# RWKV-6 attention with a gated FFN, 16 batch rows on one core: the low half of x from VectorE instead of GpSimd, and another order of the steps

## The chip, the cores and the metric

The kernel runs on one core of a Trainium2 chip. The metric is the device time of one execution in microseconds (us), the median of several executions. The profile is of one execution, and its span runs from the first instruction to the last. Engines: PE is TensorE, DVE is VectorE, ACT is ScalarE, POOL is GpSimd, SP is SyncE, which here only issues DMAs.

## What is computed

For each of 16 batch rows (512 tokens of 256 channels) a layer norm is followed by an RWKV-6 attention and by an FFN whose output gates it. Cut from the reference:

```python
xn = _layernorm(x, axis=-1)
# attention on xn
delta = shifted - x                              # x is xn here
xp = jnp.tanh((x + delta * mu0) @ W_x0.T)        # 5 parts of rank 32
mus = einsum('blnr,hnr->blnh', xp, W_x2) + x_bias
r, k, v, g = ((x + delta * mu_i) @ W_i.T for each i)
w = jnp.tanh((x + delta * mu_w) @ W_w1.T) @ W_w2.T + b_w2
S = jnp.exp(-jnp.exp(w_t))[..., None] * S + kv   # scan over the tokens
o = layernorm per head(o) * gn_weight + gn_bias
s = (o * silu(g)) @ W_o.T
# FFN on xn, with binarized weights: the sign times a mean absolute value
h = gelu(einsum('bsd,hd->bsh', xn, bw1) + b1)
out = x + s * silu(einsum('bsh,dh->bsd', h, bw2) + b2)
```

## The kernel before

One batch row at a time is the unit of work. Every step (a small function such as `mix` or `level`) works on one batch row and belongs to one engine. Each engine has its own written list of steps: `first()` for the beginning, `body(A, F, K)` for a hardware loop of 13 turns (`Fori(2, B - 1)`), `last()` for the end. Within a turn A is the newest batch row, F the one before it, K the oldest, so that three batch rows overlap. An engine runs its list strictly in order, and between engines only semaphores order the work. Nothing is scheduled at run time: a step that stands behind a waiting step waits too.

The FFN's first product needs xn as two f16 halves. `x_transpose` (PE) puts xn transposed into PSUM (`hid_ps`); ACT copies it to `xnT` (f32, `x_out`) and to `xh` (f16, `x_high`); `x_low` then makes `xl` = xn - `xh`. Only when `xl` is there may `ffn1` of that batch row begin, which overwrites `hid_ps`.

The scan over tokens is done by six levels per batch row. For level l: `expand` (ACT, writes `Rx`), `level` (PE, writes `back_ps`), `select` (DVE, COPY_PREDICATED into `PT`), `r_step` (DVE) and `k_step` (POOL), both in place on `RK`. `level` l waits for `select` and `k_step` of level l-1.

The five mixes of the next batch row run in between: `mus` o (PE, into `front_ps`), `mix` o (DVE, writes `yt`), `mix_sum` o (POOL, writes `yy`), then a projection (`w_rank`, `r_proj`, `k_proj`, `v_proj`, `g_proj` on PE). `k_proj` waits for `mix` 3. It does so because it overwrites half of the `front_ps` that `mix` 3 reads.

The layer norm begins with `ln_stats_step` on DVE: it waits for the DMA of the batch row's x, makes four BN_STATS and four BN_AGGR, and ends with a four-element add per partition, `var_eps`. Then come `ln_power` (POOL), `ln_offset` (DVE) and `ln_apply` (ACT).

```python
def ln_stats_step(n, p, _):
    dve.wait_ge(x_loaded, 16 * n)
...
def k_proj(n, p, _):
    pe.wait_ge(yt_ready, NMU * p + 4)
```

SP's list per turn is `load_x` A, `load_residual` K, `stack` A, `store` K. `stack` issues 16 small DMAs that copy `xph` and `xpl` into `xps`. So the load of the next batch row's x is issued only after the 16 DMAs of `stack` and after the `store`.

In `last()`, `keep_busy` fills PE's waits with matmuls whose result is not used.

Of the kernel before, what the change touches and what calls it, by code (L numbers as in the profile page):

```python
# [5 lines left out]
ALU = mybir.AluOpType  # L6
# [11 lines left out]
def rwkv6_gated_ffn(nc, x, mu0, wx0, wx2, x_bias, wr, ww1, ww2, b_w2, wk, wv, wg, bonus,  # L18
# [44 lines left out]
    with ExitStack() as ctx:  # L63
# [271 lines left out]
        def _(sp):  # L335
# [34 lines left out]
            def first():  # L370
                do(load_residual, ROW0)
                do(load_x, ROW1)
                do(stack, ROW0)
                do(stack, ROW1)
                do(load_x, ROW2)
                do(store, ROW0)
                do(stack, ROW2)
# [17 lines left out]
        def _(act):  # L395
# [164 lines left out]
            def first():  # L560
                do(ln_apply, ROW0)
                do(sign_in, ROW0)
                do(x_out, ROW0)
                do(abs_in, ROW0)
                do(x_high, ROW0)
                do(y0_high, ROW0)
                do(sign_out, ROW0)
# [6 lines left out]
                do(gelu, ROW0, 3)  # L574
                do(gelu, ROW0, 4)
                do(w_tanh, ROW0)
                do(gelu, ROW0, 5)
                do(decay, ROW0)
                do(r_out, ROW0)
                do(gelu, ROW0, 6)  # L580
                do(k_out, ROW0)
                do(gelu, ROW0, 7)
                do(ln_apply, ROW1)
                do(expand, ROW0, 0)
# [3 lines left out]
                do(expand, ROW0, 1)  # L588
                do(g_tanh, ROW0)
                do(y0_high, ROW1)  # L590
                do(z_out, ROW0)
                do(gelu, ROW1, 0)
                do(xpw_tanhs, ROW1)
                do(xp_tanhs, ROW1)
                do(gelu, ROW1, 1)
                do(z_tanh, ROW0)
                do(expand, ROW0, 2)
                do(gelu, ROW1, 2)
                do(expand, ROW0, 3)
                do(w_tanh, ROW1)  # L600
                do(gelu, ROW1, 3)
# [7 lines left out]
                do(kt_out, ROW0)  # L609
                do(ln_apply, ROW2)  # L610
                do(gelu, ROW1, 6)
# [3 lines left out]
                do(o_square, ROW0, 1)  # L615
                do(x_high, ROW2)
                do(x_out, ROW2)
                do(expand, ROW1, 0)
                do(g_tanh, ROW1)
                do(o_affine, ROW0, 0)  # L620
                do(o_affine, ROW0, 1)
                do(expand, ROW1, 1)
                do(y0_high, ROW2)
                do(gelu, ROW2, 0)
                do(z_out, ROW1)
                do(xpw_tanhs, ROW2)
                do(gelu, ROW2, 1)
                do(xp_tanhs, ROW2)
                do(z_tanh, ROW1)
                do(gelu, ROW2, 2)  # L630
                do(expand, ROW1, 2)
                do(gelu, ROW2, 3)
                do(expand, ROW1, 3)
                do(w_tanh, ROW2)
                do(expand, ROW1, 4)
                do(gelu, ROW2, 4)
                do(decay, ROW2)
                do(r_out, ROW2)
                do(expand, ROW1, 5)

            def body(A, F, K):
                do(gelu, F, 5)
                do(k_out, F)
                do(kt_out, K)
                do(gelu, F, 6)
                do(gelu, F, 7)
                do(ln_apply, A)
                do(o_square, K, 0)
                do(v_out, F)
                do(o_square, K, 1)  # L650
                do(x_out, A)
                do(x_high, A)
                do(expand, F, 0)
                do(g_tanh, F)
                do(o_affine, K, 0)
                do(o_affine, K, 1)
                do(z_out, F)
                do(y0_high, A)
                do(gelu, A, 0)
                do(gelu, A, 1)  # L660
                do(xpw_tanhs, A)
                do(xp_tanhs, A)
                do(z_tanh, F)
                do(expand, F, 1)
                do(gelu, A, 2)
                do(expand, F, 2)
                do(gelu, A, 3)
                do(expand, F, 3)
                do(w_tanh, A)
                do(expand, F, 4)  # L670
                do(gelu, A, 4)
                do(decay, A)
                do(r_out, A)
                do(expand, F, 5)

            def last():
                do(gelu, ROWZ, 5)
                do(k_out, ROWZ)
                do(kt_out, ROWY)
                do(o_square, ROWY, 0)  # L680
# [6 lines left out]
                do(gelu, ROWZ, 6)  # L687
                do(expand, ROWZ, 2)
                do(expand, ROWZ, 3)
                do(expand, ROWZ, 4)  # L690
                do(g_tanh, ROWZ)
# [6 lines left out]
                do(z_tanh, ROWZ)  # L698
                do(o_affine, ROWZ, 0)
                do(o_affine, ROWZ, 1)  # L700

# [3 lines left out]
        def _(pool):  # L705
# [71 lines left out]
            def first():  # L777
                do(ln_power, ROW0)
                do(x_low, ROW0)
                do(h_low, ROW0, 0)  # L780
                do(h_low, ROW0, 1)
                do(h_low, ROW0, 2)
                do(mix_sum, ROW0, 0)
                do(h_low, ROW0, 3)
                do(h_low, ROW0, 4)
                do(mix_sum, ROW0, 1)
                do(mix_sum, ROW0, 2)
                do(clear_rx, ROW0)
                do(h_low, ROW0, 5)
                do(ln_power, ROW1)  # L790
                do(h_low, ROW0, 6)
                do(mix_sum, ROW0, 3)
                do(h_low, ROW0, 7)
                do(mix_sum, ROW0, 4)
                do(x_low, ROW1)
                do(diagonal_in, ROW0)
                do(h_low, ROW1, 0)
                do(k_step, ROW0, 0)
                do(h_low, ROW1, 1)
                do(mix_sum, ROW1, 0)  # L800
                do(k_step, ROW0, 1)
                do(mix_sum, ROW1, 1)
                do(k_step, ROW0, 2)
                do(h_low, ROW1, 2)
                do(h_low, ROW1, 3)
                do(k_step, ROW0, 3)
                do(mix_sum, ROW1, 2)
                do(ln_power, ROW2)
                do(k_step, ROW0, 4)
                do(h_low, ROW1, 4)  # L810
                do(k_step, ROW0, 5)
                do(h_low, ROW1, 5)
                do(mix_sum, ROW1, 3)
                do(mix_sum, ROW1, 4)
                do(h_low, ROW1, 6)
                do(h_low, ROW1, 7)
                do(o_power, ROW0, 0)
                do(o_power, ROW0, 1)
                do(x_low, ROW2)
# [12 lines left out]
                do(k_step, ROW1, 4)  # L832
                do(mix_sum, ROW2, 2)
                do(k_step, ROW1, 5)
                do(mix_sum, ROW2, 3)
                do(h_low, ROW2, 5)

            def body(A, F, K):
                do(ln_power, A)
                do(h_low, F, 6)  # L840
# [4 lines left out]
                do(x_low, A)  # L845
# [12 lines left out]
                do(k_step, F, 4)  # L858
                do(mix_sum, A, 2)
                do(k_step, F, 5)  # L860
                do(mix_sum, A, 3)
                do(h_low, A, 5)

            def last():
                do(mix_sum, ROWZ, 4)
                do(o_power, ROWY, 0)
                do(o_power, ROWY, 1)
                do(diagonal_in, ROWZ)
                do(k_step, ROWZ, 0)
                do(h_low, ROWZ, 6)  # L870
                do(k_step, ROWZ, 1)
# [11 lines left out]
        def _(dve):  # L883
# [15 lines left out]
            def ln_offset(n, p, _):  # L899
# [3 lines left out]
                    .then_inc(offset_ready, 1)  # L903

# [248 lines left out]
            def first():  # L1153
                do(ln_stats_step, ROW0)
                do(ln_offset, ROW0)
                do(split_wx0, ROW0)
                do(shift, ROW0)
                do(first_mix, ROW0)
                do(alpha_in, ROW0)
                do(y0_low, ROW0)  # L1160
                do(split_wx2, ROW0)
# [692 lines left out]
```

## Time and profile before

| | |
|---|---|
| Median of 3 runs | 844.66 us (844.25 to 844.94) |
| Profiled execution | 844.66 us, span 842.9 us |
| PE busy | 775.4 us, 92% of the span |
| DVE busy | 672.9 us, 80% |
| ACT busy | 663.7 us, 79% |
| POOL busy | 528.9 us, 63% |
| Mean granted clock of TensorE | 0.998 of full speed |

The span is shorter than the execution by 1.76 us, which lies outside the first and last instruction. The profile modelled the ends of matmuls, so a PE at 92% can still hold short waits that its list imposes; they are read from the timeline. A "batch row" is a unit of work; a "row" is a line of the profile.

### The profile page before, as it was taken

Reading aid. Unit: us, or ns where it says so; the run is one execution under the profiler, and the core shown is the slowest. Engines: PE = TensorE matmul, PEld = TensorE weight load, DVE = VectorE, ACT = ScalarE, POOL = GpSimd, SP = SyncE. Lnnn points to the kernel's source line nnn. Section 1 sums busy time; section 2 is a strip of 40 time slices with the busy share of each in tenths; the row PEclk is TensorE's granted clock in tenths of the full one; section 3 lists DMA queues with packets and bytes.
Section 4 is the critical chain, followed back from the end, with each engine's and each line's share of the span. In section 5 each row is a group of like instructions: output and inputs, shape, how many; then the busy total and the mean of one; then the engine's idle time right before and its main releaser. Section 6 shows DMA issues by size and latency. Waiting matters only on the chain. (4 is left out here: it accounts for less than half of the span.)

```text
span 842.9 us, 23726 instructions
## 1 busy us (share of the span) xinstructions
PE 775.4 (92%) x8656; PEld 440.3 (52%) x8656; DVE 672.9 (80%) x1173; ACT 663.7 (79%) x1094; POOL 528.9 (63%) x393
## 2 busy tenths in 40 slices
PE   1879999999999999999999999999999999999886
PEld 1334545656464555656455465645556464554543
DVE  4967778878888787888878888887888888787664
ACT  6768698797878879787887979787897978789352
POOL 2657558577565857666584766758486675848231
PEclk9999999999999999999999999999999999999999
DMA  9201012030110303011020302102030200202010
GB/s 325 91 2 34 19 33 71 1 102 0 43 57 11 89 0 100 0 53 46 14 86 0 100 0 62 38 16 84 0 100 0 74 26 17 82 2 73 2 52 26
DMA packets 41116, 40.62 MB, mean 48 GB/s; under 512 B 6400, under 2 KB 39936, under 8 KB 40576
## 3 DMA queue, kind: packets, MB, share of 16 engines
q1 hardware_dynamic: 40512, 36.05, 14.2%
q10 hardware_dynamic: 576, 4.19, 1.2%
q8 instruction: 18, 0.29, 0.2%
q14 instruction: 10, 0.08, 0.0%
HBM read 23.45 MB, written 8.39 MB: 38 GB/s over the span
## 5 line engine op out<-in xcount | busy, mean ns | idle before, releaser
L729 POOL TENSOR_TENSOR hl<-hf,hh 128x512 f16<-128x512 f32 x128 | 153.9, 1207 | 92.2 <-ACT hf L430 90.9
L447 ACT ACTIVATE Rx<-RK 32x256 f32<-32x256 f32 x384 | 160.5, 418 | 13.8 <-PE back_ps L1346 4.7
L740 POOL TENSOR_TENSOR yy<-yt,xnT 128x1024 f32<-128x1024 f32 x80 | 160.6, 2008 | 3.3 <-PE ffn_ps L1346 1.7
L952 DVE SCALAR_TENSOR_TENSOR yt<-front_ps,xb_s,delta 128x512 f32<-128x512 f32 x160 | 112.7, 746 | 30.5 <-PE front_ps L1346 28.2
L430 ACT ACTIVATE hh<-hid_ps,b_s,alpha 128x512 f16<-128x512 f32 x128 | 99.3, 776 | 31.1 <-PE hid_ps L1346 24.3
L770 POOL TENSOR_TENSOR rs<-ss,minus_half 128x8 f32<-128x8 f32 x32 | 68.6, 2157 | 79.7 <-DVE ss L1059 79.7
L1015 DVE COPY_PREDICATED PT<-masks_s,back_ps 128x512 f32<-128x512 uint8 x96 | 87.3, 909 | 33.1 <-PE back_ps L1346 31.0
L1346 PE MATMUL hid_ps<-xh,sign 128*128 128x512 f16 x256 | 98.1, 383 | 12.4 <-POOL xl L763 7.8
L1346 PE MATMUL ffn_ps<-hh,sign 128*128 128x512 f16 x256 | 97.6, 381 | 1.3 <-POOL hl L729 1.3
L430 ACT ACTIVATE hf<-hid_ps,b_s,alpha 128x512 f32<-128x512 f32 x128 | 98.8, 772 | 0.0
L1346 PE MATMUL hid_ps<-xl,sign 128*128 128x512 f16 x256 | 98.0, 383 | 0.0
L1346 PE MATMUL ffn_ps<-hl,sign 128*128 128x512 f16 x256 | 97.0, 379 | 0.0
L1346 PEld LDWEIGHTS back_ps<-Rx,RK 64*64 64x64 f32 x3072 | 54.3, 134 | 56.1 <-issue 56.1
L1346 PE MATMUL back_ps<-Rx,RK 64*64 64x64 f32 x3072 | 66.7, 224 | 12.1 <-DVE PT L1015 9.2
L722 POOL TENSOR_TENSOR RK<-RK,D 128x256 f32<-128x256 f32 x80 | 54.0, 675 | 35.4 <-PE back_ps L1346 35.4
L756 POOL TENSOR_TENSOR PT<-ident_q,p 128x1024 f32<-128x1024 f32 x16 | 30.6, 1914 | 62.0 <-DVE p L1000 62.0
L1028 DVE TENSOR_TENSOR RK<-RK,D 128x256 f32<-128x256 f32 x80 | 56.6, 708 | 7.8 <-ACT Rx L447 7.8
L1346 PE MATMUL front_ps<-wv_s,yy 128*128 128x256 f32 x256 | 58.0, 380 | 2.2 <-issue 1.5
L1346 PE MATMUL back_ps<-og,wo_s 128*128 128x512 f32 x128 | 57.8, 594 | 2.2 <-DVE og L1073 2.2
L1346 PE MATMUL front_ps<-yy,wg_s 128*128 128x512 f32 x128 | 57.7, 594 | 1.4 <-ACT vf L498 1.4
L408 ACT ACTIVATE xt<-xt,offset,rstd 128x256 f32<-128x256 f32 x64 | 33.2, 590 | 28.1 <-DVE offset L902 28.1
L1346 PEld LDWEIGHTS front_ps<-wv_s,yy 128*128 128x128 f32 x256 | 48.5, 190 | 10.7 <-issue 2.0
(121 smaller groups left out, 1546.3 us busy)
## 6 DMA issues: line engine op xcount, KB each, us to landing
xt<-in_x SPq DMA_DIRECT2D x16, 512.0 KB, 4.2
xres<-in_x SPq DMA_DIRECT2D x16, 512.0 KB, 3.9
out_y<-xres SPq DMA_DIRECT2D x16, 512.0 KB, 3.3
xps<-xph SPq DMA_DIRECT2D x128, 32.0 KB, 1.9
xps<-xpl SPq DMA_DIRECT2D x128, 32.0 KB, 1.9
Rx<-in_w_cols ACTq DMA_DIRECT2D x1, 1024.0 KB, 7.1
w_stage<-in_w_rows ACTq DMA_DIRECT2D x1, 1024.0 KB, 9.8
yy<-in_w_cols ACTq DMA_DIRECT2D x1, 1024.0 KB, 12.0
```

The costliest lines, as they stand in the source:

```text
L408: last = act.activation(xt[:, c, :], xt[:, c, :], ACT.Identity, bias=offset[:, c:c + 1], scale=rstd[:, c:c + 1])
L430: act.activation(dst[:, m % 2, :], hid_ps[:, m % 2, :], ACT.Gelu, bias=b1_s[:, m:m + 1], scale=alpha1[:, m:m + 1]).then_inc(done, 1)
L447: last = act.activation(dst, src, ACT.Copy)
L722: pool.tensor_tensor(early, early, decay_of(l, 1), ALU.mult).then_inc(k_upd, 1)
L729: pool.tensor_tensor(hl[:, m % 2, :], hf[:, m % 2, :], hh[:, m % 2, :], ALU.subtract)\
L740: pool.tensor_tensor(yy[:, o % 2, :].rearrange("p (a t) -> p a t", a=HB), yt[:, o % 2, :].rearrange("p (a t) -> p a t", a=HB), xnT[:, :, 1 ...
L756: pool.tensor_tensor(PT[:, :, :], ident_q[:, :].unsqueeze(1).to_broadcast([P, CH, Q]), p0[:, :].unsqueeze(2).to_broadcast([P, CH, Q]), ALU ...
L770: pool.tensor_tensor(rs[:, half], ss[:, half], minus_half[:, half], ALU.pow)\
L952: last = dve.scalar_tensor_tensor(yt[:, o % 2, a * T:(a + 1) * T], front_ps[:, a * T:(a + 1) * T], xb_s[:, a, k:k + 1], delta[:, a, :], AL ...
L1015: dve.copy_predicated(dst, msk, src).then_inc(sel_done, 1)
L1028: dve.tensor_tensor(late, late, decay_of(l, 0), ALU.mult).then_inc(r_upd, 1)
L1346: last = pe.matmul(dst, a, b, start=start and k == 0, stop=stop and k == len(pairs) - 1, skip_group_check=True)
```

## The change

`x_low` leaves POOL and goes to DVE. It now subtracts `xh` from the transposes in PSUM (`hid_ps`) and not from `xnT`. All engines' lists are written in another order. SP's loop body is as it was, while the loop bodies of the other four engines now begin at another point of the turn. The core of the diff:

```diff
-            def x_low(n, p, _):
-                pool.wait_ge(xnT_ready, n)
-                pool.wait_ge(xh_ready, n)
-                pool.tensor_tensor(xl[:, :, :], xnT[:, :, 1:T + 1], xh[:, :, :], ALU.subtract)\
-                    .then_inc(xl_ready, 1)
...
+            def x_low(n, p, _):
+                dve.wait_ge(xnT_ready, n)
+                dve.wait_ge(xh_ready, n)
+                dve.tensor_tensor(xl[:, :, :], hid_ps[:, :, :], xh[:, :, :], ALU.subtract)\
+                    .then_inc(xl_ready, 1)
```

In DVE's `first()`, `split_wx2` moves from behind `y0_low` to ahead of `shift`:

```diff
                 do(split_wx0, ROW0)
+                do(split_wx2, ROW0)
                 do(shift, ROW0)
+                do(x_low, ROW0)
                 do(first_mix, ROW0)
```

`masks_in`, which stood ahead of `mix` 3 of the first batch row, moves behind `y0_low` of the second. In PE's `last()`, `ffn1` 7 and `ffn2` 6 move in between the levels of the last batch row, while the fillers stay:

```diff
                 do(level, ROWZ, 2)
+                do(ffn2, ROWZ, 6)
                 keep_busy(3)
                 do(level, ROWZ, 3)
+                do(ffn1, ROWZ, 7)
                 keep_busy(3)
```

DVE in the loop, before. Here D3 to D5 are the decays that `r_step` 3 to 5 use, the COPY_PREDICATED rows are `select` 2 to 5, the rows that write `yt` are `mix` 2 and 3; the loop then turns, and `ln_stats_step` and `mix` 4 follow.

```order
L1028 TENSOR_TENSOR RK<-RK,D3 128x32x8
...
L952 SCALAR_TENSOR_TENSOR yt<-front_ps,xb_s,delta 128x512 x2
L1015 COPY_PREDICATED PT<-masks_s,back_ps 128x128x4
L1015 COPY_PREDICATED PT<-masks_s,back_ps 128x64x8
L1028 TENSOR_TENSOR RK<-RK,D4 128x16x16
L1015 COPY_PREDICATED PT<-masks_s,back_ps 128x32x16
...
L952 SCALAR_TENSOR_TENSOR yt<-front_ps,xb_s,delta 128x512 x2
...
L1028 TENSOR_TENSOR RK<-RK,D5 128x8x32
L1015 COPY_PREDICATED PT<-masks_s,back_ps 128x16x32
```

DVE at the same place, now:

```order
L1024 TENSOR_TENSOR RK<-RK,D3 128x32x8
...
L948 SCALAR_TENSOR_TENSOR yt<-front_ps,xb_s,delta 128x512 x2
...
L1011 COPY_PREDICATED PT<-masks_s,back_ps 128x128x4
...
L1024 TENSOR_TENSOR RK<-RK,D4 128x16x16
L1011 COPY_PREDICATED PT<-masks_s,back_ps 128x64x8
...
L877 BN_STATS stats<-xt 128x6 x4
L882 BN_AGGR meanvar<-stats 128x2 x4
...
L886 TENSOR_SCALAR var_eps<-meanvar 128x4
L1011 COPY_PREDICATED PT<-masks_s,back_ps 128x32x16
...
L948 SCALAR_TENSOR_TENSOR yt<-front_ps,xb_s,delta 128x512 x2
```

`r_step` 4 moved ahead of `select` 3. `ln_stats_step` moved from behind `select` 5 to the place between `select` 3 and `select` 4, ahead of `mix` 3.

POOL over the same part of the loop, now. The rows on `RK` are `k_step` 4 and 5, those that write `yy` are `mix_sum` 2 and 3, `rstd` is `ln_power`, `hl` is `h_low` 5.

```order
L722 TENSOR_TENSOR RK<-RK,D4 128x16x16
...
L740 TENSOR_TENSOR yy<-yt,xnT 128x1024
...
L722 TENSOR_TENSOR RK<-RK,D5 128x8x32
...
L748 TENSOR_TENSOR rstd<-var_eps,minus_half 128x4
...
L729 TENSOR_TENSOR hl<-hf,hh 128x512
...
L740 TENSOR_TENSOR yy<-yt,xnT 128x1024
```

Before, `ln_power` stood behind `mix_sum` 3 and `h_low` 5; it moved up behind `k_step` 5. `k_step` 4 and `mix_sum` 2 directly behind it are in the order of before.

## Rows read from the trace of the kernel before

**Rows 1.** Timeline of DVE: start, length, instruction, idle time before it:

```profile
349.84 0.69 DVE L975 COPY RK<-rkF 128x1024 f32<-128x1024 f32 x1
...
354.59 0.69 DVE L1065 TENSOR_TENSOR on<-back_ps,rs 128x512 f32<-128x512 f32 x1 [0.93 <-POOL rs L770]
...
379.57 0.70 DVE L1015 COPY_PREDICATED PT<-masks_s,back_ps 128x512 f32<-128x512 uint8 x1 [1.36 <-PE back_ps L1346]
...
380.17 1.38 DVE L1028 TENSOR_TENSOR RK<-RK,D 128x256 f32<-128x256 f32 x1
...
382.10 0.71 DVE L1015 COPY_PREDICATED PT<-masks_s,back_ps 128x512 f32<-128x512 uint8 x1 [0.55 <-PE back_ps L1346]
...
383.41 1.41 DVE L952 SCALAR_TENSOR_TENSOR yt<-front_ps,xb_s,delta 128x512 f32<-128x512 f32 x2 [0.59 <-PE front_ps L1346]
...
385.68 1.39 DVE L887 BATCH_NORM_STATS2 stats<-xt 128x6 f32<-128x256 f32 x4
...
387.68 1.04 DVE L896 TENSOR_SCALAR var_eps<-meanvar 128x4 f32<-128x4 f32 x1
...
388.78 1.41 DVE L952 SCALAR_TENSOR_TENSOR yt<-front_ps,xb_s,delta 128x512 f32<-128x512 f32 x2
...
398.72 0.69 DVE L975 COPY RK<-rkF 128x1024 f32<-128x1024 f32 x1
```

**Rows 2.** Busy us of PE, PEld, DVE, ACT, POOL in one steady batch row:

```profile
350.00:398.88 48.88, 47.28 (x540) 27.20 (x539) 40.77 (x73) 40.80 (x69) 33.09 (x24) 1.00 0.14 43
```

**Rows 3.** Timeline of POOL over the same batch row:

```profile
354.53 2.06 POOL L763 TENSOR_TENSOR xl<-xnT,xh 128x1024 f16<-128x1024 f32 x1
...
382.64 2.00 POOL L740 TENSOR_TENSOR yy<-yt,xnT 128x1024 f32<-128x1024 f32 x1
...
387.55 1.15 POOL L729 TENSOR_TENSOR hl<-hf,hh 128x512 f16<-128x512 f32 x1
```

**Rows 4.** Timeline of PE over the same batch row:

```profile
356.69 0.38 PE L1346 MATMUL hid_ps<-xh,sign 128*128 128x512 f16 x1 [0.36 <-issue]
...
384.16 0.69 PE L1346 MATMUL back_ps<-Rx,RK 64*64 64x64 f32 x32
...
384.94 1.98 PE L1346 MATMUL front_ps<-yy,wk_s 128*128 128x512 f32 x4
```

**Rows 5.** Groups by line and shape (busy us, mean ns):

```profile
L961 DVE SCALAR_TENSOR_TENSOR sg<-tg,front_ps 128x1024 f32<-128x1024 f32 x16 | 19.4, 1213 | 0.0
```

**Rows 6.** Timeline of SP's DMA queue over the same batch row:

```profile
377.35 0.39 SPq L338 DMA_DIRECT2D xt<-in_x  x1
```

**Rows 7.** DMA issues near 380 us, KB and us to landing:

```profile
xt<-in_x SPq DMA_DIRECT2D x1, 512.0 KB, 3.9
```

**Rows 8.** The source line of var_eps, ns min, median, max:

```profile
L896 DVE TENSOR_SCALAR var_eps<-meanvar x16: 169/1040/1048, 6.2 to 729.9; 128x4 f32<-128x4 f32 x16
```

**Rows 9.** Timeline of DVE and POOL at 92.4 us:

```profile
92.41 2.30 DVE L1028 TENSOR_TENSOR RK<-RK,D 128x256 f32<-128x256 f32 x1
...
92.43 2.00 POOL L740 TENSOR_TENSOR yy<-yt,xnT 128x1024 f32<-128x1024 f32 x1
```

**Rows 10.** DMA issues of the first 20 us, columns as in rows 7:

```profile
b_s<-in_b SPq DMA_DIRECT2D x1, 4.0 KB, 11.2
```

**Rows 11.** Timeline of the start, PE and DVE:

```profile
47.52 3.53 PE L1346 MATMUL front_ps<-yy,wk_s 128*128 128x512 f32 x4 [3.24 <-DVE yt L952]
...
21.50 2.98 DVE L1113 TENSOR_TENSOR wx_s<-wx_f,wx_s 32x1280 f16<-32x1280 f32 x2
...
38.67 3.72 DVE L1097 COPY ident_q<-ident_s 64x64 f32<-64x64 f32 x1
...
61.00 3.10 DVE L916 SCALAR_TENSOR_TENSOR y<-delta,mu_s,xnT 128x512 f32<-128x512 f32 x2
```

**Rows 12.** Us, PE busy (x), granted clock, DMA share, GB/s at the start:

```profile
49.00:51.00 2.00, 2.00 (x4) 0.50 0.00 0
```

**Rows 13.** Timeline of PE in the last batch row:

```profile
810.87 0.69 PE L1346 MATMUL back_ps<-Rx,RK 64*64 64x64 f32 x32 [0.27 <-DVE PT L1015]
```

More of the change, by code:

```diff
@@ L831, in first @@
                 do(h_low, ROW2, 4)
[L832 to L836, printed above, removed]
             def body(A, F, K):
+                do(k_step, K, 4)
+                do(mix_sum, F, 2)
+                do(k_step, K, 5)
                 do(ln_power, A)
+                do(h_low, F, 5)
+                do(mix_sum, F, 3)
                 do(h_low, F, 6)
@@ L857, in body @@
                 do(h_low, A, 4)
[L858 to L862, printed above, removed]
             def last():
+                do(k_step, ROWY, 4)
+                do(mix_sum, ROWZ, 2)
+                do(k_step, ROWY, 5)
+                do(mix_sum, ROWZ, 3)
                 do(mix_sum, ROWZ, 4)
@@ L1213, in first @@
                 do(o_normalise, ROW0, 0)
-                do(shift, ROW2)
+                do(x_low, ROW2)
                 do(o_normalise, ROW0, 1)
                 do(o_gate, ROW0, 0)
-                do(r_step, ROW1, 0)
+                do(shift, ROW2)
                 do(o_gate, ROW0, 1)
@@ L1321, in last @@
                 do(select, ROWZ, 4)
+                do(r_step, ROWZ, 5)
                 do(select, ROWZ, 5)
-                do(r_step, ROWZ, 5)
-                do(g_silu, ROWZ)
                 do(states, ROWZ)
@@ L1681, in first @@
                 do(level, ROW1, 4)
-            def body(A, F, K):
-                do(ffn2, F, 3)
-                do(mus, F, 3)
-                do(ffn2, F, 4)
-                do(level, K, 5)
-                do(k_proj, F)
-                do(k_transpose, K)
-                do(ffn1, F, 6)
+                do(ffn2, ROW2, 3)
+                do(mus, ROW2, 3)
+                do(ffn1, ROW2, 6)
+                do(level, ROW1, 5)
+                do(k_proj, ROW2)
+                do(k_transpose, ROW1)
+                do(ffn2, ROW2, 4)
+            def body(A, F, K):
                 do(mus, F, 4)
                 do(updates, K)
+                do(ffn2, F, 5)
                 do(ffn1, F, 7)
-                do(ffn2, F, 5)
                 do(v_proj, F)
@@ L1730, in body @@
                 do(level, F, 4)
-            def last():
-                do(mus, ROWZ, 3)
-                do(ffn2, ROWZ, 3)
-                do(level, ROWY, 5)
-                do(k_proj, ROWZ)
-                do(k_transpose, ROWY)
+                do(ffn2, A, 3)
+                do(mus, A, 3)
+                do(ffn2, A, 4)
+                do(level, F, 5)
+                do(k_proj, A)
+                do(k_transpose, F)
+                do(ffn1, A, 6)
+            def last():
                 do(mus, ROWZ, 4)
```

312 lines of the change are left out of this document (154 added, 158 removed).

## The prediction

> **What bounds the kernel now.** I read the timelines of all engines over one steady batch row. The same `take` step of two neighbouring batch rows starts at 349.84 and at 398.72 us [rows 1], so one turn of the loop takes 48.88 us. PE is busy for 47.28 us of such a stretch, DVE for 40.77, ACT for 40.80 and POOL for 33.09 [rows 2]. So PE bounds the loop and all other engines have slack in sum. Only two things can make a turn shorter: less PE work (there is none, the matmuls are the same) or less of the 1.6 us in which PE waits. Much more can make it longer: anything that PE's list comes to wait for. The page's share of busy time says nothing about that; the place of each wait does. So the question at each moved step is which PE step stands behind it, and when that step runs.
>
> **x_low on DVE.** POOL needed 2.06 us for it, from 354.53 to 356.59 [rows 3], and `ffn1` 0 of the new batch row starts at 356.69 after an idle 0.36 us [rows 4]. On DVE no row shows this operation. The nearest is `g_silu`, also 1024 elements with one operand in PSUM and one in SBUF: 1213 ns [rows 5]. I take 1.2 us. DVE has room for it: it idles 0.93 us ahead of `o_normalise` 1 [rows 1], and `shift`, which stood in front of that idle time, moves behind `o_normalise` 1, where DVE waits for ACT anyway. So DVE loses nothing, and `xl` is ready some 2 us earlier. The gain is bounded from above by the whole idle 0.36 us. It is bounded from below by about nothing, since PE's list now puts `o_transpose` 1 ahead of `ffn2` 7, and that transpose needs `o_normalise` 1, which ends only at 354.59 + 0.69 = 355.28. PE waits there in place of the old wait. I take 0.05 us a turn.
>
> **ln_stats_step moved up: the term that decides.** Before, it began at 385.68, behind `select` 5, and nothing on PE's path stood close behind it but `mix` 4 at 388.78 [rows 1]. Now it stands ahead of `select` 4 and `mix` 3. Step by step:
>
> 1. `r_step` 4 (1.38 us at 380.17) moves ahead of `select` 3, into the idle 1.36 us before it [rows 1]. `select` 3 still starts at 379.57 and ends at 380.27. That frees the time behind `select` 3, into which `ln_stats_step` now falls.
> 2. Its x is not there yet. SP issues the load at 377.35 [rows 6], because the 16 issues of `stack` and the `store` stand ahead of it, and SP's loop is not changed. A load lands 3.9 us after its issue [rows 7]: 381.25. DVE waits 1.0 us.
> 3. The statistics take 387.68 - 385.68 = 2.0 us up to `var_eps` [rows 1], which is then due at 383.25.
> 4. `var_eps` is tiny. But it took 1.04 us at the median and 0.17 at the least [rows 8]. In this batch row it ran from 387.68 to 388.72, and POOL's `h_low` ran from 387.55 to 388.70 [rows 1, 3]: it ended when POOL's operation ended. The same is seen in an `r_step` of 2.30 us beside a `mix_sum` of 2.00 us [rows 9]. In the new order POOL's `mix_sum` 2 is in flight from 382.64 to 384.64 [rows 3], since `k_step` 4 and it keep their order. So `var_eps` ends at about 384.7.
> 5. `select` 4 then takes 0.7 us up to 385.4, and `mix` 3, held by nothing else since 383.41, runs 1.41 us to 386.75. `level` 5 (384.16) waits for the former, `k_proj` (384.94) for the latter [rows 4]. `k_proj` started 0.12 us behind the end of `mix` 3; it now starts at 386.87, 1.93 us late.
> 6. Behind `k_proj` stand `k_transpose`, `ffn1` 6, `mus` 4, `updates`, `v_proj` and the whole rest of the turn, and PE's next waits (on `xl`, on POOL's powers, on ACT's tanh) hang on chains that begin in these very steps, so they move along. Nothing gives the 1.93 us back. The next `stack`, and so the next load, moves along too.
>
> What is given back: `mix` 4 started at 388.78, right behind `var_eps`. Without it, it could start about 0.1 us sooner. Sum of a turn: +1.93 - 0.05 - 0.1 = +1.78 us. Over 13 turns: +23.1 us. The price of step 4 is bounded from both sides. If `var_eps` costs only its 0.17 us, `mix` 3 starts at about 384.0, and `k_proj` is late by 0.6 us; if it waits for the whole `mix_sum`, by 1.93. I take the upper end, since the rows at the same line show the wait as long as the POOL operation lasts.
>
> The row says that DVE stands still until the POOL operation ends. The Trainium skill says so in general (SBUF — State Buffer, section "SBUF: two separate sides"): the port pair that VectorE and GpSimd share is an exclusive lock, held for a whole instruction by whichever started first, and not a split of bandwidth. By that rule, the trace agrees. With a split instead of a lock the sum would be the lower end of step 4, near 848 us, and with the lock it is the upper end. By the same rule `x_low`, with one input in PSUM, would not take the pair, so it neither waits nor blocks there.
>
> **The start.** Two things pull. Against: `split_wx2` now stands ahead of `shift` and waits for the last of the mix loads. That DMA lands 11.2 us after an issue at about 5.1 us [rows 10], so at 16.3, and the split's own subtractions take 2.98 us [rows 11]. `shift`, `x_low` and the first `y0` stand behind that. Most of it comes back, because the same work and `centre_wv` no longer stand ahead of the first `mix`; I estimate the first `mix` 1.7 us late. For: the `ident_q` copy of 3.72 us at 38.67 [rows 11] goes away from ahead of `mix` 3. In front of `k_proj` PE sat idle for 3.24 us, after which its matmuls took 3.53 us for what takes 1.98 in the loop [rows 4, 11], at a granted clock of 0.50, which is 1.2 GHz [rows 12]. If PE is kept fed there, that is 1.6 us. `first_mix` of the second batch row took 3.10 us [rows 11] beside POOL's `x_low`, where two such instructions need 1.4 us in the loop: 1.7 us. I take -3 us, between -6 (both gains in full, and the idle too) and +2 (the late start in full).
>
> **The end.** `ffn2` 6 and `ffn1` 7, four matmuls or 0.86 us each, stand now in the chain of levels of the last batch row, where PE waits only 0.27 us ahead of `level` 3 [rows 13] and the fillers were kept. Two of them minus two such waits is 1.2 us at most, and nothing at least; with `ffn1` 6 ahead of `mus` 4 of the same batch row I take +0.9 us.
>
> **Sum.** 844.66 + 23.1 - 3.0 + 0.9 = 865.7 us; the profiled execution's own time, 844.66, is also the median of the runs. I say 865.5.
>
> **Rivals.**
>
> - *The wait for x, but no wait for POOL* (chance 0.12). It needs x to land before about 380.7, so that `var_eps` gets in between `k_step` 4 and `mix_sum` 2, or a lock that is looser than I read it. `k_proj` is 0.6 us late, a turn +0.45: +5.9 - 2.1 = +3.8, 848.5 us. Against it: x would have to be 0.6 us early, and the loads show 3.9.
> - *Faster: the move hits a gap* (0.15). If x is there when DVE comes to it at 380.27, which needs an issue or a landing 1.0 us sooner, statistics and `var_eps` end by 382.5 ahead of `mix_sum` 2, and `mix` 3 still starts at 383.41. Then only the gains are left: between 0.15 and 0.36 + 0.1 = 0.46 us a turn, 2 to 6 us, and the 2.1 of start and end: 836.5 to 840.5, about 839.5. For it speaks that DVE idles 2.5 us in three waits there [rows 1]; against it, SP's queue.
> - *The clock falls too* (0.06). PE's new waits, some 1.4 us ahead of `level` 5 and 0.7 ahead of `k_proj`, could do each turn what 3.24 us of idling did at the start. At 1.6 us more a turn: 865.5 + 20.8 = 886 us. Each wait is far shorter than that one, hence the small chance.
>
> **How the numbers follow.** The likeliest case has 0.67, with a range of its own from 858 to 873: 0.3 us a turn either way and the bounds of the start. To leave out no more than 2 in 10, the range takes in the first rival and half of the second: 840 to 874. No change means within 0.2% (1.7 us), about what can be told here. Faster 0.15 (the second rival), same 0.04 (its weak end and the first rival's), slower 0.81.
>
> **What would show it.** In the loop of the changed kernel: a DVE idle of about 1 us ahead of BN_STATS, ended by the DMA of x; a `var_eps` of about 1.4 us that ends with a POOL `yy`; PE idle about 1.4 us ahead of the level matmuls and 0.7 ahead of `k_proj`; a turn of 50.6 to 50.7 us with PE busy the same 47.3; `xl` at about 1.2 us on DVE. At the start, `k_proj` at full clock and the first `mix` later than 30.81. I am wrong if BN_STATS starts without a wait, or if `var_eps` stays at 0.17 us.

## The result and the profile after

The changed kernel takes **876.72 us** (median of 4 runs, 873.45 to 879.48), the kernel before 844.52 us beside it: ratio 1.0374, 95% interval 1.0353 to 1.0395. The forecast was 865.5 us, in a range of 840 to 874. It is slower, as forecast, and the waits that were forecast are there, but the time lies 11.2 us above the forecast and outside the range. The profiled execution took 879.48 us, with a span of 877.7 us against 842.9 before, 34.8 us more. All that follows splits these 34.8 us.

**The mark.** ScalarE makes `xh` once in each batch row, so its start marks the turns. Timeline of ScalarE, rows 2 and 15 (start, length in us, instruction), first before:

```profile
105.56 1.03 ACT L420 ACTIVATE xh<-hid_ps 128x1024 f16<-128x1024 f32 x1
...
742.82 1.04 ACT L420 ACTIVATE xh<-hid_ps 128x1024 f16<-128x1024 f32 x1
```

and after:

```profile
107.88 1.05 ACT L420 ACTIVATE xh<-hid_ps 128x1024 f16<-128x1024 f32 x1
...
774.55 1.03 ACT L420 ACTIVATE xh<-hid_ps 128x1024 f16<-128x1024 f32 x1
```

Up to row 2 the changed kernel is 2.3 us later. The 13 turns take 666.67 us against 637.26, 29.4 more. From row 15 to the end it is 103.15 us against 100.08, 3.1 more.

**Two kinds of turn.** The 13 turns after are not alike. Five take 50.2 us, eight 51.9 (one of them, the first, 52.3). One of each, as windows (us, then busy us of PE, PEld, DVE, ACT, POOL with their instructions, granted clock, DMA share, GB/s), to be held against the row of before [rows 2]:

```profile
312.51:364.40 51.89, 48.95 (x539) 27.92 (x538) 42.77 (x73) 40.38 (x69) 30.72 (x24) 0.97 0.14 40
416.30:466.50 50.20, 47.27 (x539) 27.27 (x538) 42.91 (x73) 40.27 (x69) 30.71 (x24) 1.00 0.14 42
```

In the second, PE is busy 47.27 us, as before, and waits 1.3 us longer. In the first the granted clock is below 1.00 in the mean, 0.97, and PE is busy 1.68 us longer for the same 539 instructions. Below, a stretch at a granted clock of 0.50 is called a fall.

**The wait that was forecast.** The stretch around the moved statistics, VectorE, after [rows 1 and 8 are its counterpart]:

```profile
392.79 0.71 DVE L1011 COPY_PREDICATED PT<-masks_s,back_ps 128x512 f32<-128x512 uint8 x1
394.62 1.41 DVE L877 BATCH_NORM_STATS2 stats<-xt 128x6 f32<-128x256 f32 x4 [1.12 <-DMA xt<-in_x]
...
396.63 1.39 DVE L886 TENSOR_SCALAR var_eps<-meanvar 128x4 f32<-128x4 f32 x1
397.93 0.69 DVE L1011 COPY_PREDICATED PT<-masks_s,back_ps 128x512 f32<-128x512 uint8 x1
398.53 1.40 DVE L948 SCALAR_TENSOR_TENSOR yt<-front_ps,xb_s,delta 128x512 f32<-128x512 f32 x2
```

The load of x and GpSimd's `mix_sum` 2, the two things that it meets [rows 6 and 3 before]:

```profile
390.45 0.39 SPq L338 DMA_DIRECT2D xt<-in_x  x1
```

```profile
396.00 2.00 POOL L740 TENSOR_TENSOR yy<-yt,xnT 128x1024 f32<-128x1024 f32 x1
```

The load is issued at 390.45 and VectorE starts on it at 394.62. `var_eps` of four elements a partition takes 1.39 us and ends at 398.02, with the `yy` of 396.00 + 2.00. `select` 4 and `mix` 3 stand behind both, and TensorE waits for each of them [rows 4 before]. The same place of TensorE in a turn where the clock falls (346.87), and in one at full clock (450.65):

```profile
346.87 0.69 PE L1346 MATMUL back_ps<-Rx,RK 64*64 64x64 f32 x32 [1.35 <-DVE PT L1011]
348.08 3.11 PE L1346 MATMUL front_ps<-yy,wk_s 128*128 128x512 f32 x4 [0.52 <-DVE yt L948]
350.98 1.06 PE L1504 MATMUL back_ps<-ident_s,RK 128*128 128x128 f32 x4
...
450.65 0.69 PE L1346 MATMUL back_ps<-Rx,RK 64*64 64x64 f32 x32 [1.34 <-DVE PT L1011]
451.87 1.98 PE L1346 MATMUL front_ps<-yy,wk_s 128*128 128x512 f32 x4 [0.53 <-DVE yt L948]
```

The waits are the same in both. In the first turn `k_proj` behind them takes 3.11 us in place of 1.98, and `k_transpose` 1.06 in place of 0.60: the granted clock goes from 1.00 to 0.50, which is 2.4 to 1.2 GHz, right behind the two waits. With waits of the same length the clock falls in eight turns and not in five; what picks the eight is not shown.

**x_low** takes 1.22 us on VectorE, in the mean of 16, as in the prediction [rows 3 and 5 before]:

```profile
L898 DVE TENSOR_TENSOR xl<-hid_ps,xh 128x1024 f16<-128x1024 f32 x16 | 19.6, 1224 | 0.1
```

So the loop's 29.4 us split in two. Without falls 12 turns would be 50.2 us and the first 50.6, which is 15.9 us over before: 1.32 a turn in twelve of them, and 0.2 in the first, which took 50.4 before. Eight falls at 1.69 us (51.90 less 50.21) are 13.5. The start and the end hold one fall each as well; before, only the start did [rows 12].

### The profile page after: what moved, and what is told of

It reads as the page before. It is cut to its first block and busy times, and to the rows that moved or that the text cites. A ratio compares the mean times of both kernels' runs of the same rounds, so it can differ in the third digit from the quotient of the medians.

```text
span 877.7 us, 23778 instructions
## 1 busy us (share of the span) xinstructions
PE 791.3 (90%) x8656; PEld 447.4 (51%) x8656; DVE 695.1 (79%) x1189; ACT 656.8 (75%) x1094; POOL 492.4 (56%) x377
## 5 line engine op out<-in xcount | busy, mean ns | idle before, releaser
L764 POOL TENSOR_TENSOR rs<-ss,minus_half 128x8 f32<-128x8 f32 x32 | 57.8, 1818 | 77.2 <-DVE ss L1055 77.2
L722 POOL TENSOR_TENSOR RK<-RK,D 128x256 f32<-128x256 f32 x80 | 57.8, 722 | 54.5 <-PE back_ps L1346 54.5
L1024 DVE TENSOR_TENSOR RK<-RK,D 128x256 f32<-128x256 f32 x80 | 60.9, 761 | 13.0 <-ACT Rx L447 13.0
L515 ACT ACTIVATE on<-back_ps 128x512 f32<-128x512 f32 x32 | 19.0, 595 | 68.4 <-PE back_ps L1346 68.4
L1346 PE MATMUL front_ps<-xps,wx_s 128*128 128x512 f16 x160 | 48.0, 382 | 6.9 <-issue 4.9
```

The source lines that it names most:

```text
L515: act.activation(on[:, b * HG:(b + 1) * HG, :].rearrange("p a b -> p (a b)"), back_ps[:, b * BANK:(b + 1) * BANK], ACT.Square).then_inc(os ...
L722: pool.tensor_tensor(early, early, decay_of(l, 1), ALU.mult).then_inc(k_upd, 1)
L764: pool.tensor_tensor(rs[:, half], ss[:, half], minus_half[:, half], ALU.pow)\
L1024: dve.tensor_tensor(late, late, decay_of(l, 0), ALU.mult).then_inc(r_upd, 1)
L1346: last = pe.matmul(dst, a, b, start=start and k == 0, stop=stop and k == len(pairs) - 1, skip_group_check=True)
```

## The experiments

The reading to be tested is: the early statistics make two waits on TensorE, through a late x and a blocked `var_eps`, and these waits make the clock fall. The rivals are that the order of the other steps makes the waits, or the falls, or both, and that `x_low` on VectorE costs the turn. All ratios are against the kernel before on the same chip.

**e1: the statistics put back.**

```diff
                 do(select, K, 3)
-                do(ln_stats_step, A)
                 do(select, K, 4)
...
                 do(select, K, 5)
-                do(ln_offset, A)
+                do(ln_stats_step, A)
                 do(mix, F, 4)
                 do(states, K)
                 do(spread, K)
+                do(ln_offset, A)
```

On GpSimd `ln_power` goes back behind `h_low` 5, and on ScalarE `ln_apply` behind `gelu` 7.

> The changed kernel with one part of it undone in the loop alone: the statistics of the next x go back behind select 5 on VectorE, ln_offset behind spread, ln_power behind h_low 5 on GpSimd, ln_apply behind gelu 7 on ScalarE. In the trace of the changed kernel a turn takes 50.21 us, or 51.90 where the granted clock falls in it (8 of 13), against 48.89 before. Theory A (the early statistics make the waits, and the waits make the clock fall): VectorE's wait for x is gone, no clock fall in the 13 turns, the turn back at 48.8 to 48.9, so 13 x 1.32 + 8 x 1.69 = 30.7 us less, near 849 us. Theory B (the clock falls come from the new order of the other lists): the turn is 48.9 or 50.6, with some 8 falls, near 862 us. Theory C (the other moves or x_low on VectorE cost the turn): turn above 50 us, over 870 us.

Measured 837.9 us, ratio 0.9925 (0.9906 to 0.9945), span 834.4. Twelve of the 13 turns take 48.35 to 48.39 us, the first 48.1, and none has a fall:

```profile
104.42 1.05 ACT L420 ACTIVATE xh<-hid_ps 128x1024 f16<-128x1024 f32 x1
...
732.95 1.03 ACT L420 ACTIVATE xh<-hid_ps 128x1024 f16<-128x1024 f32 x1
```

The place of the statistics is thus the whole loss of the loop and more: with them back the loop is 8.7 us faster than before (628.53 against 637.26). Theory A holds for the waits and the falls, but it was 11 us too high. Against the profiled run of e1, 836.15 us, it was 12.6 too high: 7.4 in the loop, where it allowed the rest of the change no gain, and 3.5 at the start and 1.7 at the end, which have the lists of the changed kernel but in this run no fall. The rest gains 0.52 us a turn, and 2.3 in the first. So the two waits, 1.34 + 0.53 = 1.87 us, are the full price a turn (50.21 less 48.37 = 1.84), and 0.52 of it was hidden in the net figure.

**e2: x loaded earlier, the statistics left where the change put them.**

The first lines are of SyncE's loop, the others of ScalarE's.

```diff
             def body(A, F, K):
-                do(load_x, A)
                 do(load_residual, K)
...
                 do(gelu, F, 1)
+                do(load_x, A)
                 do(xpw_tanhs, F)
```

> The changed kernel with the load of the next x issued from ScalarE's queue behind gelu 1 of the turn, in place of SyncE's queue behind the store; the early statistics stay. Theory A (the wait for x is first, and only because of it does var_eps meet GpSimd's mix_sum 2 of 2.00 us): statistics start 1.12 us sooner, var_eps is done before mix_sum 2 starts and takes its 0.17 us, the waits of level 5 (1.34) and k_proj (0.52) go, no clock falls in the turns: turn 48.9 to 49.2 us, near 849 to 853 us. Theory B (var_eps is blocked wherever it stands, by 1.2 us): turn near 49.7 us, with clock falls left: 860 to 870 us. Theory C (ScalarE pays for the issue, or the load 10 us sooner disturbs others): no gain, 875 us.

Measured 839.8 us, ratio 0.9937 (0.9915 to 0.9958). The turn is 48.37 us, that of e1. The statistics start with no wait, and `var_eps`, done before the `yy` of 573.47, takes 0.17 us. The load's issue, then VectorE, then GpSimd:

```profile
550.64 0.39 ACTq L561 DMA_DIRECT2D xt<-in_x  x1
```

```profile
570.85 1.39 DVE L881 BATCH_NORM_STATS2 stats<-xt 128x6 f32<-128x256 f32 x4
...
572.85 0.17 DVE L890 TENSOR_SCALAR var_eps<-meanvar 128x4 f32<-128x4 f32 x1
```

```profile
573.47 1.99 POOL L744 TENSOR_TENSOR yy<-yt,xnT 128x1024 f32<-128x1024 f32 x1
```

The statistics themselves, 2.0 us on VectorE, cost nothing at this place once x is there. What costs is the late load: it holds VectorE for 1.1 us directly, and for 1.2 more because it pushes `var_eps` under GpSimd's instruction. ScalarE paid nothing for the issue. Theory A, and as in e1 the time is lower than it said, by the 0.52 us a turn.

**e3: the other wait alone.** `var_eps` is done by GpSimd, and x stays late.

```diff
             def ln_power(n, p, _):
...
+                pool.tensor_tensor(var_eps[:, :], meanvar[:, :, 1], eps_s[:, :], ALU.add)\
+                    .then_inc(ln_var, 1)
...
             def ln_stats_step(n, p, _):
...
-                dve.tensor_scalar(var_eps[:, :], meanvar[:, :, 1], LN_EPS, None, ALU.add)\
-                    .then_inc(ln_var, 1)
```

> The changed kernel with the addition of eps (var_eps) moved from VectorE to GpSimd ahead of ln_power; VectorE still waits 1.12 us for x. Theory A (half of the cost is var_eps held until mix_sum 2 ends): VectorE is free 1.3 us sooner for select 4 and mix 3, level 5 waits under 0.2 us in place of 1.34, k_proj under 0.3, and the clock falls go with the waits: turn near 49.0 us, near 850 us. Theory B (the wait for x alone makes the delay, var_eps's length hides in it): under 0.3 us a turn gained, and 8 falls left: 873 to 877 us.

Measured 844.63 us, ratio 1.0000 (0.9986 to 1.0014), no fall in the loop, turns of 48.7 to 48.9 us behind two of 49.8 and 49.6. VectorE still waits for x, but `level` 5 does not wait at all and `k_proj` only 0.48:

```profile
574.06 1.41 DVE L882 BATCH_NORM_STATS2 stats<-xt 128x6 f32<-128x256 f32 x4 [1.20 <-DMA xt<-in_x]
575.87 0.68 DVE L1012 COPY_PREDICATED PT<-masks_s,back_ps 128x512 f32<-128x512 uint8 x1
```

```profile
576.72 0.69 PE L1347 MATMUL back_ps<-Rx,RK 64*64 64x64 f32 x32
577.90 1.98 PE L1347 MATMUL front_ps<-yy,wk_s 128*128 128x512 f32 x4 [0.48 <-DVE yt L949]
```

So e2 takes away the whole 1.84 us a turn and e3 some 1.4 of it, and the halves do not simply add. The slack ahead of `level` 5 just covers the late x, that ahead of `k_proj` all but 0.48 us of it, and the late x and the blocked `var_eps` together are more than both.

**e4: TensorE kept at work in the waits.** `fill` makes so many matmuls of 128x512 into the half of `hid_ps` that is free there; nobody reads them.

```diff
                 do(ffn2, A, 4)
+                do(fill, A, 5)
                 do(level, F, 5)
+                do(fill, A, 2)
                 do(k_proj, A)
```

> The changed kernel with 5 matmuls of 128x512 ahead of level 5 and 2 ahead of k_proj, whose results nobody reads (some 0.22 us each, in the waits of 1.34 and 0.52 us). It leaves the waits as they are and only keeps TensorE at work in them. Theory A (the waits make the clock fall): no falls in the 13 turns, the turn 50.2 to 50.4 us everywhere, 8 x 1.69 = 13.5 us less: 861 to 866 us. Theory B (the falls have another cause): the falls stay, 876 to 879 us.

Measured 864.21 us, ratio 1.0228 (1.0196 to 1.0260), 12.5 us less than the changed kernel. One turn, and the same place in it:

```profile
557.60:607.78 50.18, 48.86 (x546) 27.86 (x545) 42.96 (x73) 40.23 (x69) 30.72 (x24) 1.00 0.14 42
```

```profile
590.44 1.24 PE L1346 MATMUL hid_ps<-sign 128*128 128x512 f16 x5
591.94 0.69 PE L1346 MATMUL back_ps<-Rx,RK 64*64 64x64 f32 x32 [0.26 <-DVE PT L1011]
592.57 0.60 PE L1346 MATMUL hid_ps<-sign 128*128 128x512 f16 x2
593.16 1.98 PE L1346 MATMUL front_ps<-yy,wk_s 128*128 128x512 f32 x4
```

Twelve turns take 50.18 to 50.20 us, the length of the changed kernel's turns at full clock. One fall is left in the loop, in the first turn of 51.97. There `level` 5 and `k_proj` still belong to `first()`, to which the edit added no `fill`, and TensorE waits 2.09 and 0.39 us. Where the waits are filled the delays are as they were and the falls are gone: this is what shows that the idle stretches brought them, and prices them (the 13 turns take 654.27 us against 666.67, 12.4 less for seven falls). Why they brought eight falls and not thirteen it does not show.

**e5 and e6: x_low alone, and all but x_low.** e5 is the kernel before with `x_low` on VectorE between `o_normalise` 0 and 1, and with `shift` behind `o_normalise` 1 as in the changed kernel. e6 is e1 with `x_low` back on GpSimd.

The edit of e6 in the loop, first GpSimd's list and then VectorE's:

```diff
                 do(o_power, K, 1)
+                do(x_low, A)
                 do(h_low, A, 0)
...
                 do(o_normalise, K, 0)
-                do(x_low, A)
                 do(o_normalise, K, 1)
```

> The kernel before with one part of the change alone: x_low on VectorE from the transposes in PSUM, between o_normalise 0 and 1, every other step in its old order. With the statistics put back (e1) the turn came to 48.37 us, 0.52 less than before, where the prediction had counted 0.05 for x_low and nothing else. Theory A (x_low gains nothing, the new order of the other steps does): turn 48.8 to 48.9, time within 1 us of before, 844 to 845 us. Theory B (the 0.52 comes from GpSimd's 2.06 us set free): turn near 48.4, 838 us. Theory C (1.2 us more on VectorE ahead of o_normalise 1 cost where the order is not fitted to it): turn over 49.0, over 847 us.

> The kernel of e1 (the change with the statistics put back in the loop) with x_low back on GpSimd from SBUF behind o_power, where it was before; the new order of all else stays. The counterpart of e5. Theory A (the order gains 0.52 us a turn without x_low): turn near 48.4, 837 to 839 us. Theory B (x_low gains it): turn 48.8 to 48.9, 843 to 845 us. Theory C (each needs the other: the new order with x_low of 2.06 us on GpSimd delays the first ffn1 of the next row): turn over 49.0 us, over 846 us.

e5: 846.49 us, ratio 1.0022 (1.0011 to 1.0033), turn 48.75. e6: 849.52 us, ratio 1.0052 (1.0034 to 1.0069), turn 48.81. Before 48.89, both together (e1) 48.37. Alone each gains 0.14 and 0.08 us a turn, together 0.52. By its turn e5 comes nearest to its Theory A (`x_low` gains next to nothing) and e6 to its Theory B (`x_low` gains it all), so neither part has the gain to itself. Theory C of e6 says that each needs the other, which is so, but its size, over 49.0, is wrong, and so is its path: the first `ffn1` of the next row, which it has delayed, starts 5.40 us behind the mark in e6 and in e1. In the timeline of e5 TensorE's idle of 0.36 us ahead of `ffn1` 0 [rows 4] is gone, and most of it comes back in the steps behind. Why each needs the other shows in e6. GpSimd and VectorE, at the same place:

```profile
550.72 2.06 POOL L763 TENSOR_TENSOR xl<-xnT,xh 128x1024 f16<-128x1024 f32 x1
```

```profile
551.39 2.47 DVE L909 TENSOR_TENSOR delta<-xnT 128x1024 f32<-128x1024 f32 x1
553.79 1.28 DVE L1073 TENSOR_TENSOR og<-og,sg 128x512 f32<-128x512 f32 x2
```

and VectorE in e1, with nothing on GpSimd:

```profile
543.18 1.22 DVE L905 TENSOR_TENSOR delta<-xnT 128x1024 f32<-128x1024 f32 x1
544.58 1.36 DVE L1069 TENSOR_TENSOR og<-og,sg 128x512 f32<-128x512 f32 x2 [0.17 <-ACT og L523]
```

The new order puts `shift` (both inputs in SBUF) where GpSimd's `x_low` ran. There it takes 2.47 us in place of 1.22, and what stands behind it on VectorE, the gate for `o_proj` and the first `y0`, comes later. TensorE's `o_proj`, here of e6, starts 7.33 us behind the mark of its turn (547.88) in place of 7.13:

```profile
555.21 3.67 PE L1346 MATMUL back_ps<-og,wo_s 128*128 128x512 f32 x8
```

Its first product on `y0h`, behind that `o_proj`, starts 11.43 us behind the mark in place of 11.00, and with that 0.43 nearly the whole difference of the two turns (48.81 less 48.37) is there. The order is good only with `x_low` out of GpSimd.

The Trainium skill says of the port pair that the two engines share (SBUF — State Buffer, section "SBUF: two separate sides") that it is held by one of them for the whole instruction. The 2.47 us here agree with it, as the 1.39 us of `var_eps` do.

The times are worse than the turns because start and end differ: e5 reaches row 2 at 107.1 us, 1.5 later than before, with a fall of the clock at 50 to 54 us. e6 reaches it at 106.8, 1.2 later, and takes 2.2 us more from row 15 to the end.

**e7 and e8: the start, and the version the runs point to.** e7 is e1 with `split_wx2` of the first row behind `y0_low`; e8 adds GpSimd's `var_eps` of e3.

```diff
                 do(split_wx0, ROW0)
-                do(split_wx2, ROW0)
                 do(shift, ROW0)
...
                 do(y0_low, ROW0)
+                do(split_wx2, ROW0)
```

> The kernel of e1 with split_wx2 of the first row back behind y0_low on VectorE. In the trace of e1 VectorE waits 7.55 us at 8.9 us for the DMA of the mix weights with shift and x_low queued behind it, and TensorE 10.81 us for xl. Theory A (that wait is on the path of the start): the first ffn1 goes from 22.8 to near 14 us, and 2 to 6 us of it reach the second row: 832 to 836 us. Theory B (what stands behind, the sums of the weights for sign 2 and the first mixes, sets the start anyway): under 1 us, 837 to 838 us.

> The kernel of e7 with the addition of eps on GpSimd as in e3: the version that the runs point to. In e1 var_eps takes 1.0 us in the mean on VectorE, 2.08 us at 35.9 us of the start, beside GpSimd's work. Theory A (TensorE is the bound and nothing waits for that 1.0 us in the loop): turn 48.37 still, only the start gains 0 to 2 us, 831 to 836 us. Theory B (VectorE's free 1.0 us a turn shortens the wait of level 2, 0.26): turn 48.1, 828 to 832 us. Theory C (GpSimd's second small instruction delays mix_sum 4): turn 48.6, 838 us or more.

e7: 836.74 us, ratio 0.9905 (0.9891 to 0.9918). e8: 838.15 us, ratio 0.9916 (0.9903 to 0.9929). Neither can be told from e1. VectorE's wait for the weights is gone in e7, but TensorE then waits for ScalarE's signs, and at `k_proj` the gain is spent:

```profile
19.18 0.61 PE L1346 MATMUL hid_ps<-xh,sign 128*128 128x512 f16 x1 [6.55 <-ACT sign L544]
...
49.84 1.98 PE L1346 MATMUL front_ps<-yy,wk_s 128*128 128x512 f32 x4 [0.64 <-DVE yt L948]
```

The first `mix` is at 32.95 us against 32.65 in e1. A fall sits right in that stretch of e7 (granted clock 0.53 from 30.5 to 37.5), so what the edit is worth without it was not seen. e9 below has the same start with a fall half as long and reaches row 2 at 105.0 us, against 105.9 in e7 and 104.4 in e1. Theory B stands for the time as measured. e8 leaves the turn at 48.36, so TensorE is the bound there, as its Theory A had it; the 0 to 5 us that this theory gave the start did not come.

**e9 and e10: the end.** From the mark of row 15 to the end e1 and e7 take 101.45 us and before 100.08. e9 puts `g_silu` of the last row back behind `r_step` 5, e10 also `ffn1` 7, `ffn2` 6, `h_low` 6 and `z_tanh`, in the kernel of e7.

```diff
                 do(diagonal_out, ROWZ)
-                do(g_silu, ROWZ)
                 do(select, ROWZ, 0)
...
                 do(r_step, ROWZ, 5)
+                do(g_silu, ROWZ)
```

> The kernel of e7 with one piece of the end lists undone: g_silu of the last row (1.2 us on VectorE) goes back from ahead of select 0 to behind r_step 5, with g_tanh and the two smaller moves beside it. From ScalarE's xh of the last row to the end e1 and e7 take 101.45 us, before 100.08; in e7 level 1 of the last row waits 1.28 us for select 0 in place of 0.43. Theory A (g_silu ahead of select 0 costs its wait, 0.85 us): the end at 100.6 us, the time 0.8 us under that of e7. Theory B (what level 1 waits more was saved ahead of it; the place that costs is behind level 5): no change, within 0.3 us. Theory C (g_silu behind r_step 5 delays states): 0.5 us and more slower.

> As e9, with the rest of the end of the last row undone too: ffn1 7 and ffn2 6 of the last row back at their old places on TensorE, ahead of level 1 and behind updates, h_low 6 ahead of k_step 1, z_tanh ahead of o_affine. Theory A (the end lists cost 1.37 us against before): the end back at 100.1 us, 1.3 us under e7. Theory B (the loop hands the last row over later in the new order, and the lists are innocent): the end stays above 101 us.

Smaller moves go back with them (`g_tanh`, `decays`, the last two of VectorE's scan).

e9: 837.07 us, ratio 0.9900 (0.9881 to 0.9918). e10: 837.32 us, ratio 0.9907 (0.9887 to 0.9927). Level 1 of the last row in e9:

```profile
800.14 0.69 PE L1346 MATMUL back_ps<-Rx,RK 64*64 64x64 f32 x32 [1.29 <-DVE PT L1011]
```

and in e10:

```profile
799.28 0.69 PE L1346 MATMUL back_ps<-Rx,RK 64*64 64x64 f32 x32 [0.44 <-DVE PT L1011]
```

`g_silu` is innocent, as Theory B of e9 had it: with it gone from there the wait is the same, and the end too (103.1 us, less 1.70 for a fall that makes `o_proj` 5.37 us long in place of 3.67):

```profile
787.93 5.37 PE L1346 MATMUL back_ps<-og,wo_s 128*128 128x512 f32 x8 [1.92 <-DVE og L1069]
```

The wait shrank only with `ffn1` 7 back in it, which fills it, and that gained nothing there: `level` 1 starts 64.6 us behind the mark in e10 and in e7. The end in e10 is 100.95 us, 0.5 less than e7, between its two theories. The other 0.9 is not in what was put back. The timelines show 0.6 of it already at the `o_proj` of the row before the last, 54.1 us behind the mark in place of 53.5, first before and then e10:

```profile
796.35 3.67 PE L1346 MATMUL back_ps<-og,wo_s 128*128 128x512 f32 x8 [1.06 <-DVE og L1073]
```

```profile
788.76 3.67 PE L1346 MATMUL back_ps<-og,wo_s 128*128 128x512 f32 x8 [1.92 <-DVE og L1069]
```

Before, `ffn2` 4 of the last row ran ahead of that `o_proj`, 51.4 us behind the mark, and in e10 it runs at 31.6, ahead of `level` 5. No run puts it back, so that this is the cause is not shown.

**e11: the statistics two steps later.**

```diff
                 do(select, K, 3)
-                do(ln_stats_step, A)
                 do(select, K, 4)
                 do(mix, F, 3)
+                do(ln_stats_step, A)
                 do(r_step, K, 5)
```

> The changed kernel with the statistics of the next x two steps later on VectorE, behind mix 3 in place of ahead of select 4; nothing else is moved. In the changed kernel x lands at 394.6 us of the span, and select 4 and mix 3 would end at 395.5 without the statistics ahead of them. Theory A (place, not amount: only select 4 and mix 3 have TensorE waiting): no wait for x, level 5 and k_proj start without a wait, turn 48.4 to 48.8 us, no clock falls in the loop, 838 to 843 us. Theory B (the 2 us on VectorE and ln_power ahead of mix_sum 3 on GpSimd make the next steps late wherever they stand: select 5, mix_sum 3, mix 4): turn 49.2 to 50.2 us, over 850 us.

Measured 856.68 us, ratio 1.0128 (1.0107 to 1.0149), turn 49.84 without falls. There is no wait for x, and `var_eps` is short, since the `yy` is over:

```profile
586.46 1.39 DVE L877 BATCH_NORM_STATS2 stats<-xt 128x6 f32<-128x256 f32 x4
...
588.46 0.17 DVE L886 TENSOR_SCALAR var_eps<-meanvar 128x4 f32<-128x4 f32 x1
...
589.01 0.71 DVE L1011 COPY_PREDICATED PT<-masks_s,back_ps 128x512 f32<-128x512 uint8 x1
```

```profile
589.86 0.63 PE L1504 MATMUL back_ps<-ident_s,RK 128*128 128x128 f32 x4 [1.29 <-DVE PT L1011]
```

Now the 2 us stand ahead of `select` 5, and `k_transpose` waits 1.29 us for it. Theory B was right: the place must have slack for all that is queued behind, and here `select` 5 had less than `select` 4 has with x on time (e2).

## Why the prediction was right and wrong

**The deciding term** was right in its mechanism and close in size. It had 1.0 us of wait for x (measured 1.12), `var_eps` 1.4 long and ending with `yy` (1.39, to within 0.02 us), `level` 5 waiting 1.4 and `k_proj` making it 1.93 in all (1.34 and 0.53, 1.87). e2 and e3 show that both halves are real, and e1 that nothing else in the change makes them. The first rival, a wait for x without the block, is refuted by the length of `var_eps`.

**x_low and the order** were undersized. They were taken at -0.05 us a turn, with 0.36 as the bound; together they give 0.52. The prediction costed `x_low` against the old order and the moves one at a time. e5, e6 and e1 show 0.14, 0.08 and 0.52: the gain is in the pair, as GpSimd's `x_low` would have doubled `shift` in the new order. So the waits' net was 1.32 us a turn in place of 1.78. The loop without its falls lost 15.9 us in place of 23.1. Of the 7.2 us between them some 4.5 are this gain (0.52 a turn in place of 0.05 and 0.1 for an earlier `mix` 4), 1.1 the waits (1.84 us a turn in place of 1.93), and 1.6 the first turn, which lost 0.2 us in place of 1.78. All this made the forecast too high.

**The clock is the step that failed.** The prediction kept PE busy at 47.3 us in every turn, and gave the falling clock 0.06 as its third rival, at 1.6 us a turn in all 13 and 886 us. It fell in eight of 13, at 1.69 us each: 13.5 us. The price was right and the chance was not. The reason that the prediction gives is that each new wait is far shorter than the 3.24 us of the start. And before, where TensorE waited 1.6 us a turn, no clock fell in the loop. But those waits were shorter still, the largest of them in the timeline of before this one:

```profile
374.68 0.69 PE L1346 MATMUL back_ps<-Rx,RK 64*64 64x64 f32 x32 [0.54 <-DVE PT L1015]
```

The change put 1.34 and 0.52 us next to each other, with one `level` of 0.69 us between, and the prediction had itself forecast both.

**The start** was taken at -3.0 and came out at +2.3. `split_wx2` waited 7.81 us for the DMA as foreseen, and `k_proj` ran at full clock, 1.98 us, but the fall did not go away. It moved to 41.5 us, where the granted clock is 0.52:

```profile
41.50:44.90 3.40, 3.40 (x9) 1.27 (x10) 2.36 (x5) 0.67 (x1) 3.40 (x3) 0.52 0.18 48
```

e1 and e4 have the same lists for the start and no fall there, and reach row 2 at 104.4 and 104.1 us in place of 107.9. So without a fall the lists are 1.1 to 1.5 us ahead of before, which had a fall of some 1.6 us itself (`k_proj` 3.53 us in place of 1.98): an estimate from these numbers leaves nothing for the lists alone. The 3.5 us between the changed kernel and e1 (107.9 less 104.4) have three parts. The DMA is 0.26 us later (7.81 against 7.55 in e1). The fall costs 1.75: from the first `mix` to `k_proj` it is 17.49 us (34.33 to 51.82) against 15.74 (32.65 to 48.39). The rest, 1.4 us, lies ahead of the first `mix`. TensorE's f16 matmuls of 128x512, 0.38 us elsewhere, take 0.63 at first, and they do so until 31.3 us in the changed kernel, first here, but in e1 only until 25.6:

```profile
30.83 0.63 PE L1346 MATMUL front_ps<-y0h,wx_l 128*128 128x512 f16 x1
...
31.53 0.38 PE L1346 MATMUL front_ps<-y0h,wx_h 128*128 128x512 f16 x1
```

```profile
24.88 0.63 PE L1346 MATMUL hid_ps<-xl,sign 128*128 128x512 f16 x1
...
25.65 0.38 PE L1346 MATMUL hid_ps<-xl,sign 128*128 128x512 f16 x1
```

The profile prints a granted clock of 1.00 for 26 to 30 us of the changed kernel, so the lower level is read here from the lengths alone. The lists are the same, so what makes it last 6 us longer stays open.

**The end** was taken at +0.9 and came out at +3.1: 1.4 that e1 and e7 show too, and 1.7 for a fall at 830 us. The prediction laid its 0.9 to `ffn2` 6 and `ffn1` 7 in the chain of levels. Only `ffn2` 6 is new there, since `ffn1` 7 stood behind `level` 0 before; e10 puts both back and gains 0.5.

The sum: 15.9 + 13.5 in the loop, 2.3 at the start, 3.1 at the end are the 34.8. Of it 13.5 + 1.7 + 1.7 us are falls and 1.4 the slow matmuls of the start, 18.3 in all that hang on the clock. Without those the run of 879.5 would by this estimate have been 861.2, inside the range; e4, with most falls gone, measured 864.2. The four times of the changed kernel lie near 873.8 and 879.4. The spans of the lower two are 5.3 to 6.0 us shorter at a slightly higher mean clock (0.983 and 0.982 against 0.981 and 0.979). Only one of the upper was profiled, so what sets them apart stays open.

## What to carry to other kernels

Before moving a step up on an engine, look at when its input lands and at what each step behind it is waited for: here 2 us of work were free in the one place with x early (e2), and cost 1.5 us a turn two steps later (e11) and 1.8 with x late. When a forecast puts new waits next to each other on TensorE, price the clock at once with them, and test it by filling the waits. Cost moves of steps in pairs where two engines share the SBUF side, since a step that is worth next to nothing alone can be what makes the order work.

## What the runs showed of the hardware

- TensorE waits of 1.34 and 0.52 us, with 0.69 us of matmuls between them, were followed by a granted clock of 0.50 in 8 of 13 turns; a single wait of 1.29 us a turn (e11) in none. With the same delays filled with seven matmuls (1.24 and 0.60 us) the clock fell only in the one turn that was not filled. The other 5 turns with waits of 1.34 and 0.52 us had no fall, and neither had the first turn of e3 with 1.21 and 0.52, so such waits make a fall possible and not certain.
- A fall of the clock costs 1.7 us where TensorE is busy throughout (51.90 against 50.21, 5.37 against 3.67), and as much at the start (17.49 against 15.74 from the first `mix` to `k_proj`).
- The same start lists ran their first f16 matmuls at 0.63 us each until 25.6 us in one run (e1) and until 31.3 in another (the changed kernel), against 0.38 afterwards, which is worth 1.4 us.
- A VectorE instruction that started while one of GpSimd ran ended behind it: `shift` beside `x_low` took 2.47 us in place of 1.22 (e6), `var_eps` beside `mix_sum` 2 took 1.39 in place of 0.17.
- A load of 512 KB issued from ScalarE's queue 20 us ahead of use, in place of SyncE's 4 us ahead, cost ScalarE nothing that the turn shows (48.37 us in e1 and e2).
